# Sixteen gathered rows per token: four VectorE additions moved to ScalarE scalings and TensorE accumulation

## What was changed

ScalarE scales rows 0 to 3 and also rows 12 to 15, into eight slots of `part[t]`, over slots w+1 to w+4. VectorE adds rows 4 to 7 and 8 to 11 onto the first four. TensorE accumulates all eight. A new semaphore, `scaled_last`, tells that the last four are scaled; GpSimd's next gather into the tile and TensorE's accumulation wait for it.

```diff
-        part = [sb(f"part{t}", [128, 4, 2 * C]) for t in range(TILES)]
+        part = [sb(f"part{t}", [128, 8, 2 * C]) for t in range(TILES)]
...
                     hold(pool, s["weighed"], i * (6 * NG) + (3 * (b * NG + x) + t + 1), passed["pool"])
+                    hold(pool, s["scaled_last"], i * (6 * NG) + (3 * (b * NG + x) + t + 1), passed["pool"])
...
-                for y in range(4):
-                    last = nc.tensor.matmul(Gb, part[t][:, y, :], ident[:], start=(y == 0), stop=(y == 3))
+                pe.wait_ge(s["scaled_last"], i * (6 * NG) + (3 * g + t + 4))
+                for y in range(8):
+                    last = nc.tensor.matmul(Gb, part[t][:, y, :], ident[:], start=(y == 0), stop=(y == 7))
...
                 for y in (2 * half, 2 * half + 1):
-                    last = nc.scalar.activation(part[t][:, y, :], rows[t][:, y, :], ACT.Copy, scale=share[g % NG][:, t, y:y + 1])
-                if half == 1:
-                    last.then_inc(s["scaled"], 1)
+                    r = y if y < 4 else y + 8
+                    last = nc.scalar.activation(part[t][:, y, :], rows[t][:, r, :], ACT.Copy, scale=share[g % NG][:, t, r:r + 1])
+                if half in (1, 3):
+                    last.then_inc(s[("scaled", "scaled_last")[half // 2]], 1)
...
+            act.sem_inc(s["scaled_last"], 3)
...
-                        for y in range(2):
+                        for y in range(4):
                             if slot - 1 - y in WEIGH:
...
-                for r in ((4,), (8, 12))[half]:
+                for r in ((4,), (8,))[half]:
```

More of the change, by code:

```diff
@@ L577, in main @@
                  "hi", "lo", "turned", "split_sb", "rank", "ranks_ps", "ranks_sb",
-                 "far", "cell_exp", "rows_known", "scaled", "weighed", "turned_rows", "kvg_sb",
+                 "far", "cell_exp", "rows_known", "scaled", "scaled_last", "weighed", "turned_rows", "kvg_sb",
                  "q_ps", "q_sb", "v_ps", "v_sb", "negmax", "att_exp", "ln_sums", "inv_sums", "pt0", "pt0_sb",
```

## What the kernel has to compute

```
q = (x @ Wq).reshape(b, n, HEADS, DIM) * DIM ** (-0.5)
kv_scores, indices = _pk(x, Wq_pk, pk_keys)          # 16 weights and 16 row numbers per token and head
ind = indices + offsets[None, None, :, None]
k = jnp.einsum('bnhk,bnhkd->bnhd', kv_scores, keys_table[ind])
v = jnp.einsum('bnhk,bnhkd->bnhd', kv_scores, values_table[ind])
...                                                   # causal softmax attention of q, k, v
return out @ Wo
```

## The kernel as it stood

| | before |
|---|---|
| median of 3 runs | 5975.34 us (5970.73 to 5975.89) |
| time of the profiled execution | 5973.39 us |
| its span, first to last instruction | 5971.7 us |
| TensorE matmul busy | 5421.9 us (91%) |
| VectorE busy | 5011.5 us (84%) |
| GpSimd busy | 3479.0 us (58%) |
| ScalarE busy | 3083.5 us (52%) |
| mean granted TensorE clock | 0.938 |

### Its profile

How to read it: one execution, slowest core, us unless ns; L and a number is a source line. 1 busy time by engine, 2 the same in 40 slices (tenths; PEclk the granted TensorE clock), 3 DMA queues, 4 the chain that set the end, 5 groups by cost and what they waited for, 6 DMA issues and landing times. The chain is left out here.

```text
span 5971.7 us, 117833 instructions
## 1 busy us (share of the span) xinstructions
PE 5421.9 (91%) x28374; PEld 3314.9 (56%) x28374; DVE 5011.5 (84%) x22531; ACT 3083.5 (52%) x7946; POOL 3479.0 (58%) x3205
## 2 busy tenths in 40 slices
PE   5548999999999999999999999999999999999978
PEld 3434555555555555555555555555555555555547
DVE  4569988998988988889899899888988989989960
ACT  2324555555555555555555555555555555555540
POOL 0006676576665665667657666666566675765720
PEclk7558999999999999999999999999999999999985
DMA  3015555655555556555555565555555655556535
GB/s 85 16 47 144 151 156 142 162 152 148 154 151 146 155 147 164 149 154 150 149 148 153 151 161 152 148 154 147 151 152 151 157 147 151 156 141 161 154 99 147
DMA packets 465131, 851.31 MB, mean 143 GB/s; under 512 B 146349, under 2 KB 339825, under 8 KB 450225
## 3 DMA queue, kind: packets, MB, share of 16 engines
q1 hardware_dynamic: 363057, 635.60, 40.2%
q0 software_dynamic: 101376, 207.82, 13.7%
HBM read 726.37 MB, written 79.00 MB: 135 GB/s over the span
## 5 line engine op out<-in xcount | busy, mean ns | idle before, releaser
L791 POOL DMA_INDIRECT rows<-tabg,row_of x3168 | 3466.0, 1094 | 2235.9 <-issue 1391.6
L902 PE MATMUL bank<-wt,tbl 128*128 128x384 f32 x7044 | 2882.8, 491 | 0.0
L1058 ACT ACTIVATE wt<-bank 128x384 f32<-128x384 f32 x3520 | 1726.9, 491 | 2052.2 <-PE bank L930 1977.7
L902 PEld LDWEIGHTS bank<-wt,tbl 128*128 128x128 f32 x7044 | 1252.8, 192 | 241.7 <-ACT wt L1058 8.5
L926 PE MATMUL bank<-pairs,sel_score 128*128 128x384 f16 x3520 | 1164.2, 331 | 32.5 <-issue 27.9
L930 PE MATMUL bank<-drop,out 128*128 128x384 f16 x3520 | 1154.6, 328 | 8.9 <-DVE drop L1244 8.9
L1244 DVE TENSOR_TENSOR drop<-rep 128x1536 f16<-128x1536 f16 x882 | 833.8, 945 | 23.6 <-issue 14.3
L1231 DVE SCALAR_TENSOR_TENSOR part<-rows,share,part 128x128 f32<-128x128 f32 x2376 | 674.2, 345 | 57.4 <-ACT part L1028 27.9
L926 PEld LDWEIGHTS bank<-pairs,sel_score 128*128 128x128 f16 x3520 | 364.0, 103 | 436.9 <-ACT wt L1058 88.4
L930 PEld LDWEIGHTS bank<-drop,out 128*128 128x128 f16 x3520 | 348.5, 99 | 429.5 <-issue 402.2
L865 PE MATMUL bank<-kT,qT 64*66 64x66 f32 (+1 forms) x2148 | 422.1, 278 | 4.0 <-ACT qT L998 2.0
(11 more groups left out here) (179 smaller groups left out, 6790.7 us busy)
## 6 DMA issues: line engine op xcount, KB each, us to landing
tbl<-in_table SPq DMA_DIRECT2D x448, 512.0 KB, 4.2
rep<-rk_d SPq DMA_DIRECT2D x444, 384.0 KB
rows<-tabg,row_of POOLq DMA_INDIRECT x3168
pairs<-split SPq DMA_DIRECT2D x888, 48.0 KB
rep<-rk_d SPq DMA_DIRECT2D x444, 48.0 KB
kv_d<-kv_s SPq DMA_DIRECT2D x111, 192.0 KB, 2.4
kT<-kv_d SPq DMA_DIRECT2D x180, 99.0 KB
vT<-kv_d SPq DMA_DIRECT2D x180, 99.0 KB
```

Source lines behind the costliest of these rows:

```text
L791: pool.indirect_dma_start(rows[t][:, r, :], None, tabg[x], bass.IndirectOffsetOnAxis(ap=row_of[x][:, t, r:r + 1], axis=0)).then_inc(d_rows ...
L902: last = nc.tensor.matmul(kv_b[p][:, 0:BLK], tbl[p][:, c, :], wt[c % 4][:], start=(c == 0), stop=(c == CHUNKS - 1))
L1058: nc.scalar.activation(wt[c % 4][:], score_b[c % 3][:, 0:BLK], ACT.Exp).then_inc(s["probs"], 1)
```

## Timing with the edit

About level: a run takes 0.15% more time than it did.

| | before | after |
|---|---|---|
| median, 20 runs each | 5973.76 us (5969.52 to 5976.28) | 5981.17 us (5971.70 to 5993.97) |
| time of the profiled execution | 5973.39 us | 5989.77 us |
| its span | 5971.7 us | 5988.0 us |
| TensorE busy / idle in the span | 5421.9 / 549.8 us | 5571.9 / 416.1 us |
| VectorE busy | 5011.5 us | 4798.7 us |

The ratio after to before is 1.0015 with a 95% interval of 1.0008 to 1.0021: slower by 7 us, within 0.2%. I had forecast 70 us. Idle is span less busy. In the two profiled executions TensorE gained 150.0 us of busy time and lost 133.7 us of idle time, +16.3 us in all; the profiled execution of after lies 9 us above its median.

The account below looks back on a forecast made before the run. The prediction took TensorE to set the pace in the steady loop. Added matmuls of 225 us, less 80 us of weighted-row waits and 75 us of rank waits, made +70 us: 6045 us, between 6000 and 6120.

Parts of the forecast that it names:

- The added matmuls: On TensorE's path, 792 more turning matmuls at 0.30 us each, about 238 us unhidden, were taken to cost 225 us.
- TensorE's waits for the weighted rows: In the steady loop, 81.9 us of short TensorE waits for VectorE should nearly all go, giving 80 us.
- TensorE's waits for ranks: In the steady loop, 75 us of 103.6 us would go, as ranks come from VectorE's same in-order queue.
- No new wait on ScalarE's added scalings: ScalarE, busy roughly 320 us of 525, would end added scalings about four slots before the matmuls that read them.
- The strongest way to the other side: Added matmuls fill nearly all TensorE idle time, about 26 us per 525; near 5950 us (faster by over 0.2%: chance 0.06).

## Looking back

### Why the prediction was wrong

The main cause of the outcome: the change trades two costs of nearly the same size on TensorE, the engine that sets the pace. Doubling the turning matmuls alone (those that turn and add a tile's weighted rows) cost 143 us; relieving VectorE alone gained 152 us. Together the kernel moved by +7 us (ratio 1.0015). The prediction had the trade and the direction: 225 us for the matmuls less 155 us for the relief, +70 us. It mis-sized the matmuls by 82 us; the relief came out at the forecast sum by luck, since one of its two terms was wrong.

- **The added matmuls, taken as 225 us: the step that failed.** It divided the 238.2 us of busy time of 792 matmuls and read 0.30 us for each. That busy time holds more than the price of one more matmul: what is paid once for each tile, and turnings at the lower clock. On the chip the 792 added matmuls alone raised TensorE's busy time by 155 us and the kernel by 143 us. The price at full clock stands in the timeline. One tile's turning before, and then after (start, duration, instruction):

```profile
1057.40 1.05 PE L897 MATMUL bank<-ident,part 128*128 128x128 f32 x8
```

```profile
1059.69 1.95 PE L899 MATMUL bank<-ident,part 128*128 128x128 f32 x16
```

  Four more matmuls took 0.90 us, 178 us for 198 tiles; the first four carry the 0.15 us or so that is paid once. That the kernel paid 143 us and not 178 goes in part with waits and the clock: with the matmuls alone, TensorE's waits for ScalarE's `kvg_s` (its copy of the turned rows) fell by 20 us, its idle time at the loop's turn by 16 us and the time lost to the lower clock by 19 us (last section), while its waits for VectorE grew by 32 us. By these 155 us would be due; the other 12 us were not followed. The Trainium skill says of the measure ("Perfetto Trace Analysis", section "Identifying the Most-Contended Engine") that matmul busy time is no good measure of how close a kernel is to roofline, the limit of the chip, because pipelined instructions look smaller in the trace. As a price it erred the other way here: 238 us of busy time for 792 matmuls, beside 155 us for as many again.

- **TensorE's waits for the weighted rows (VectorE's `part`), expected to give 80 us: right.** They fell from 84.2 to 5.3 us over the whole span, and to 5.5 us without the added matmuls too.

- **TensorE's waits for ranks (a VectorE result that TensorE turns for the dense heads), expected to give 75 us: wrong.** They gave 23.6 us (126.2 to 102.6). The step was that ranks come from the same in-order queue, so that any work taken from it makes them earlier. They do come from it, but at fixed points of that queue VectorE stands at `oT`, the division of the attention output, until ScalarE has finished `inv_sums`, and what is saved ahead of such a point does not bring the ranks forward. VectorE's wait at `oT` grew from 176.7 to 380.2 us (by 88 us with the relief alone and by as much with the matmuls alone, so not all of it is saved work). Of the 36 multiply-adds saved in a block, only the four between `oT` and `rank` at TensorE's longest wait counted: 1.21 us, 27 us for 22 blocks. With `oT` moved three of the loop's slots later the waits for ranks in the loop fell from 81.6 to 24.8 us and the kernel from 5981 to 5874 us.

- **What the sum left out.** With the relief alone TensorE's idle time fell by 112 us, 79 of them the weighted rows and 27 the ranks, and its busy time by 41 us for the same matmuls. The time lost to the lower clock fell by 27 us in that trace; the other 14 us of busy time were not followed. So the 152 us measured are near the 155 us of the prediction because this busy time, which the sum did not have, made up for most of the 48 us that the ranks did not give.

- **The two parts do not quite add up.** Alone they make 143 - 152 = -9 us, together +7 us. Each part alone won back about as much from the lower clock (19 and 27 us) as both together (20 us). That would account for the gap, and for more than the gap, but it is read from one trace of each kernel and was not tested.

- **No new wait on ScalarE's added scalings: right.** ScalarE was busy for 310 us of 525 (estimated 320), and TensorE stood only 5 us ahead of the turning matmuls with no wait for VectorE in the profile.

In the two profiled executions the terms are: +178 for the matmuls, -79 for weighted rows, -24 for ranks, -24 for `kvg_s`, -20 for the clock, -7 at the loop's turn (27.9 to 20.6 us of `issue`): +24, where +16.3 us were measured. The idle terms add up to the 134 us by which idle time fell; the missing -8 us lie in busy time and were not followed.

The strongest way to the other side that was named, that the added matmuls fill TensorE's idle time, holds only for the waits that VectorE does not cause: with the matmuls alone these fell by 36 us, the waits for VectorE grew by 32 us, and idle time fell by 11 us in all.

### What to carry to other kernels

Price an added instruction on the bounding engine by the spacing of a longer and a shorter run of it in the timeline, or by one run that doubles it; the busy time of its group divided by the count overstated it here. What the kernel pays can be less again, where the added work fills waits of that engine. Before crediting a relieved engine with earlier results, look for the next place where that engine waits for someone else: only work between that place and the result counts, and what is saved ahead of it becomes idle time. Moving one wait behind work that does not need it, a change of one number here, was worth 107 us in the kernel after and 47 us in the kernel before, while the whole trade of work between engines cost 7 us.

### What the runs showed of the hardware

A wait of TensorE was often followed by a stretch at the lower clock, so that it cost more than its length. In windows of 10 us the granted clock was read over the whole loop; a stretch of the clock's lower level, 1.2 GHz of 2.4, shows as a window below 1.00. Before (start:end, length, busy us of TensorE's matmuls, its weight loads, VectorE, ScalarE and GpSimd, granted clock, DMA share, GB/s):

```profile
1270.00:1280.00 10.00, 8.34 (x37) 5.22 (x38) 9.59 (x59) 2.44 (x6) 7.87 (x8) 0.66 0.40 105
```

Here TensorE had waited 3.85 us for VectorE's ranks, and at the end of that wait, at 1271.45 us, it took up work at the lower level:

```profile
1271.45 0.48 PE L830 MATMUL bank<-ident,rank 128*128 128x128 f16 x3 [3.85 <-DVE rank L1166]
```

The same three matmuls took 0.33 us in the block before (at 1033.71 us), where the fall came within 1 us after their start. In the loop before there were 32 falls: one behind the long wait for ranks in each of the 22 blocks, one behind a wait for ranks of 2.88 us, and nine at the loop's turn, once a pass, where TensorE stood for 2.7 to 3.3 us with no releaser in the profile (`issue`). Summing one minus the granted clock over the windows, idle time in them included, gives 96 us lost. After, the long wait was 2.64 us, and the clock fell behind it in 18 of the 22 blocks but not in the other four:

```profile
1270.00:1280.00 10.00, 6.90 (x37) 4.93 (x35) 9.18 (x47) 1.86 (x4) 7.74 (x8) 0.83 0.30 88
2720.00:2730.00 10.00, 6.70 (x39) 4.05 (x37) 9.18 (x45) 2.92 (x7) 7.64 (x8) 1.00 0.30 87
```

Both windows hold a wait of 2.64 us; the second shows no lower clock. The loop after had 26 falls and lost 75 us. With `oT`, VectorE's division of the attention output, moved three slots later as well, there were 8, all at the loop's turn and none behind the waits for ranks of 1.0 to 1.3 us, and 20 us lost; in the kernel before with the same move, where the long wait is up to 3.6 us, 42 and 128 us. With the added matmuls alone 77 us were lost, with VectorE's relief alone 68 us. The Trainium skill ("TensorE: Matmul & The Clock Gate", section "HAM oscillation — how this bites in real kernels") says that idle stretches between bursts of matmuls throttle the clock to half and that the next burst starts slow. These traces agree in part: before, a fall followed each wait of 3.85 us, and behind 14 of these 22 waits the first matmuls already took 0.48 us, while after, 4 of the 22 waits of 2.64 us had no fall behind them. No run here changed the clock alone, so its share is read from the traces.

The runs of the kernel after spread more than those of before (22 us against 7 us), and their times follow the mean clock: 5994.0 us at 0.940, 5989.8 us at 0.941, 5971.7 us at 0.945. A wait that is followed by a fall only sometimes would make the time of a kernel vary; that it is the reason is not shown. The kernel after with the later `oT`, whose falls all lie at the loop's turn, spread by 21 us in four runs, at mean clocks of 0.947 to 0.951.
